# A Mamba-2 block with a gated MLP on one core: squares summed in other groups of chunks, and an earlier split of y

## The edit

TensorE's `squares` matmuls stood in pairs: those of chunks 0 and 1 behind `out_chunk` of chunk 0, those of 2 and 3 behind chunk 2, and so on. They now stand as 0 behind chunk 0, 1 and 2 behind chunk 1, 3 and 4 behind chunk 3, 5 and 6 behind chunk 5, and 7 behind chunk 6. TensorE's wait for the carried part (`e2_off`) moves from before chunk 0 to before the first `squares`. On VectorE, in all groups but the last, `prepare_early` (y_lo of chunk 0, tiles 0 to 6) moves ahead of `gate_last` (the sum and the gating of the last tile), with a wait for VectorE's own `x_ok`.

```diff
                 e.wait_ge(wo_hi_ok, done(n + 1))
                 e.wait_ge(wo_lo_ok, done(n + 1))
-                e.wait_ge(e2_off, done(n + 1))
                 e.wait_ge(y_diag, done(n + 1))
                 for c in range(CH):
                     q = g * CH + c
                     out_chunk(g, q, c, c % 2)
-                    if c % 2 == 0:
-
+                    if c == 0:
+                        e.wait_ge(e2_off, done(n + 1))
                         e.wait_ge(ms_ok, done(q))
                         squares(q, 0)
+                    elif c % 2 == 1 and c < CH - 1:
+                        e.wait_ge(ms_ok, done(q))
+                        squares(q, 1)
+                        squares(q + 1, 0)
+                    elif c == CH - 2:
+                        e.wait_ge(ms_ok, done(q))
                         squares(q + 1, 1)
...
                 y_carried(n)
+                if not last:
+                    e.wait_ge(x_ok, done(m + 1))
+                    prepare_early(g)
                 gate_last(n)
-                if not last:
-                    prepare_early(g)
                 for c in range(CH):
```

## The program it belongs to

```python
y = (Y_diag + Y_off).reshape(b, l + pad, NH, HD) + D_res
y = y[:, :l].reshape(b, l, DIN)                    # DIN = 8192
y = y * jax.nn.silu(gate)
yg = y.reshape(b, l, G, GROUP_SIZE)                # G = 8 groups of 1024
var = jnp.mean(yg * yg, axis=-1, keepdims=True)
y = (yg * jax.lax.rsqrt(var + EPS)).reshape(b, l, DIN) * norm_w
return y @ out_proj_w.T                            # to 512 features
```

## Baseline

| | before |
|---|---|
| median of three runs | 1825.15 us (1824.9 to 1825.88) |
| profiled execution, its own time | 1824.19 us |
| its span | 1822.4 us |
| TensorE matmul busy (PE) | 1764.4 us, 97% |
| VectorE busy (DVE) | 1393.5 us, 76% |
| ScalarE busy (ACT) | 1127.3 us, 62% |
| GpSimd busy (POOL) | 721.7 us, 40% |
| share of the chain that ended last | PE 76%, issue 11%, DVE 7%, POOL 4% |
| mean granted TensorE clock | 0.99 |

### Its profile

The page is one execution under the profiler, slowest core; times in us unless marked ns, Lnnn a source line. Parts: engine busy times, 40 slices in busy tenths (PEclk is TensorE's granted clock), DMA queues, the critical chain, the costliest instruction groups (busy, mean ns, idle before and its releaser), DMA issues.

```text
span 1822.4 us, 32928 instructions
## 1 busy us (share of the span) xinstructions
PE 1764.4 (97%) x10359; PEld 1480.5 (81%) x10359; DVE 1393.5 (76%) x1505; ACT 1127.3 (62%) x2125; POOL 721.7 (40%) x696
## 2 busy tenths in 40 slices
PE   5999999999999999999999999999999999799998
PEld 4788788888888788878888888888887888678877
DVE  6788868886888868886888688877888688874444
ACT  2788638873788458854887378837885488432221
POOL 1266215641456135522653156414661256223310
PEclk8999999999999999999999999999999999799999
DMA  4332113320333023311331123202330233102201
GB/s 142 103 111 104 58 35 105 113 81 6 109 101 116 8 69 121 98 40 51 104 121 58 35 90 111 98 6 86 110 115 17 74 99 107 47 16 78 80 19 41
DMA packets 58054, 140.42 MB, mean 77 GB/s; under 512 B 7120, under 2 KB 18672, under 8 KB 49840
## 3 DMA queue, kind: packets, MB, share of 16 engines
q1 hardware_dynamic: 58032, 140.13, 23.3%
HBM read 137.49 MB, written 2.62 MB: 77 GB/s over the span
## 4 chain that ended last, share of the span: by engine, by line
PE 76%; issue 11%; DVE 7%; POOL 4%; ACT 1%; DMA 0%; DVEq 0%; POOLq 0%; SPq 0%; ACTq 0%
PE pz L432 7%; PE pz L434 7%; PE pz L433 7%; PE px L432 7%; PE px L434 7%; PE px L433 7%; PE pd L508 6%; PE pw L518 4%; PE pw L497 4%; PE pd L531 4%; PE pd L533 4%; PE pd L532 4%; PE pw L488 3%; DVE ysum L1091 2%; DVE u L980 1%
## 5 line engine op out<-in xcount | busy, mean ns | idle before, releaser
L763 ACT ACTIVATE L<-Ab,a_col 128x128 f32<-128x128 f32 x1024 | 306.9, 389 | 13.4 <-POOL a_col L1383 5.7
L980 DVE SCALAR_TENSOR_TENSOR u<-px,convx,u 128x1022 f32<-128x1022 f32 (+2 forms) x216 | 276.2, 1279 | 26.1 <-DVE u L980 10.0
L432 PE MATMUL pz<-hT_hi,wz_hi 128*128 128x512 f32 (+1 forms) x664 | 272.6, 411 | 0.9 <-DVE u L980 0.9
L432 PE MATMUL px<-hT_hi,wx_hi 128*128 128x512 f32 (+1 forms) x664 | 267.5, 403 | 0.9 <-DVE u L980 0.8
L434 PE MATMUL px<-hT_hi,wx_lo 128*128 128x512 f32 (+1 forms) x664 | 261.0, 393 | 0.0
L434 PE MATMUL pz<-hT_hi,wz_lo 128*128 128x512 f32 (+1 forms) x664 | 260.8, 393 | 0.0
L433 PE MATMUL pz<-hT_lo,wz_hi 128*128 128x512 f32 (+1 forms) x664 | 259.7, 391 | 0.0
L433 PE MATMUL px<-hT_lo,wx_hi 128*128 128x512 f32 (+1 forms) x664 | 259.0, 390 | 0.0
L1016 DVE TENSOR_TENSOR L<-L,G 128x1024 f32<-128x1024 f32 x128 | 168.5, 1355 | 89.8 <-ACT L L775 89.8
L531 PE MATMUL pd<-wo_hi,y_hi 128*128 128x512 f32 x512 | 205.1, 401 | 4.1 <-DVE y_lo L1079 4.1
L294 POOL TENSOR_TENSOR xsd<-xs,w_st 128x384 f32<-128x384 f32 x126 | 102.0, 831 | 252.7 <-DVE xs L1022 252.7
(11 more groups left out here) (166 smaller groups left out, 3654.2 us busy)
## 6 DMA issues: line engine op xcount, KB each, us to landing
Ab<-acum_scr SPq DMA_DIRECT2D x64, 1024.0 KB, 4.7
wx_raw<-in_wpair SPq DMA_DIRECT2D x73, 256.0 KB, 3.0
wz_raw<-in_wpair SPq DMA_DIRECT2D x73, 256.0 KB, 3.1
wo_raw<-in_wo SPq DMA_DIRECT2D x64, 256.0 KB, 2.6
wx_raw<-in_w1T SPq DMA_DIRECT2D x10, 256.0 KB, 2.9
wz_raw<-in_w3T SPq DMA_DIRECT2D x10, 256.0 KB, 2.9
wo_raw<-in_w2T SPq DMA_DIRECT2D x10, 256.0 KB, 3.0
y<-in_hT SPq DMA_DIRECT2D x4, 512.0 KB, 6.5
```

The costliest lines, as they stand in the source:

```text
L432: e.matmul(ps[0:rows, b, :], w_hi[:, k, 0:rows], hT_hi[:, k, t], start=(k == 0), stop=False)
L763: a = e.activation(L[:, h, c, :], Ab[:, h, c * P:(c + 1) * P], ACT.Relu, bias=a_col[:, c, h:h + 1], scale=-1.0)
L980: e.scalar_tensor_tensor(u3[:, :, back:LEN], ps[:, :, 0:LEN - back], w(TAPS - 1 - back), u3[:, :, back:LEN], ALU.mult, ALU.add).then_inc(s ...
```

## Forecast, written ahead of the run

The prediction took TensorE (busy 97% of the span) as the bound, following VectorE in each group's tail. Seven tails at +1.0 us, less 2 us in the last group, gave +5 us: 1830 us, range 1822 to 1836.

## On the chip

New time over old: 1.0041, so close to no change.

| | before | after |
|---|---|---|
| median of six runs each | 1825.03 us | 1832.82 us |
| lowest to highest | 1824.47 to 1825.88 | 1831.3 to 1834.26 |
| profiled execution, its own time | 1824.19 us | 1832.29 us |
| its span | 1822.4 us | 1830.5 us |
| PE / DVE / ACT / POOL busy | 1764.4 / 1393.5 / 1127.3 / 721.7 us | 1768.7 / 1393.5 / 1126.7 / 721.6 us |

The kernel is slower by 7.8 us: ratio 1.0041, 95% interval 1.003 to 1.0053. No engine has more work. PE's busy time grows by 4.3 us with the same 10359 matmuls, so some of them ran longer.

The account below looks back on a forecast made before the run.

Parts of the forecast that it names:

- VectorE's chain slides by 1.0 us: Group tails: the early split (1.08 us), now ahead of the last gating product, makes that product and the chain behind 1.0 us later.
- TensorE starts chunk 2 at 412.45 instead of 411.25, chunk 4 at 424.6 instead of 423.47, and a tail costs 1.0 us: Second group's tail: TensorE waits 2 us before chunk 2; nothing later in the tail waits, so the group ends 1.0 us later.
- The 0.58 us wait for the early split: Tails of seven groups: TensorE's wait for the early split of y, 4.1 us in seven, is taken away where it stands.
- The new groups ask for the sums of chunks 2 and 4, and these bind: Group tails: the regrouped squares need `ysum` of chunks 2 and 4 one chunk earlier; these end near 412.15 and 424.3.
- 7 x 1.0 = +7 us: Seven groups, all but the last: each ends 1.0 us later, +7 us in all.
- the clock: TensorE in the tails: a clock falling behind the new 2 us waits would make the kernel slower than forecast; no size given.
- The last group gives 2 us back: Last group, VectorE order kept: chunk 1, before behind a 3.02 us wait, needs only its y_lo; 2 us taken off.

## Review

### Why the prediction was right

The forecast was 1830 us (1822 to 1836), slower with a chance of 0.66. Measured were 1832.82 us against 1825.03 us before.

The main cause of the 7.8 us is the moved split. VectorE's early split of y (1.08 us) was put ahead of the last gating product, on which ScalarE's square, and so every later sum of squares (`ysum`), hangs; TensorE follows that chain through the tail. By the traces this slide is 5.8 us over seven tails, and 2.5 us more were lost because TensorE's granted clock fell behind the longer wait in three of them. With the split moved alone the kernel took 1833.82 us, ratio 1.0045 (1.0028 to 1.0062); with the regrouped squares alone it took 1824.75 us, ratio 0.9996 (0.9987 to 1.0006).

- **VectorE's chain slides by 1.0 us.** Right, and a little smaller: 0.89 us at the first `ysum`, 0.82 us at that of chunk 2. Before, the split filled the time in which ScalarE copied and squared the last tile; now VectorE stands idle there for 0.38 and 0.66 us. The work did not grow (1393.5 us busy in both traces). It moved from a place where its engine would have waited anyway to one where others wait for it.
- **TensorE starts chunk 2 at 412.45 instead of 411.25, chunk 4 at 424.6 instead of 423.47, and a tail costs 1.0 us.** Right, and each some 0.2 us too large. Beside the start of their tails, chunk 2 begins 1.01 us and chunk 4 0.97 us later, and a tail with the full clock costs 0.82 us. The 0.58 us wait for the early split did vanish. It was no gain, because TensorE then came sooner to the next wait for VectorE: 0.54 us for the low part of y (`y_lo`) of chunk 1, which the prediction did not name, then 1.66 us for `ysum` of chunk 2, where it had 2 us.
- **The new groups ask for the sums of chunks 2 and 4, and these bind.** Right. The prediction took both parts of the change together; with the regrouping alone TensorE waited for just these two sums, 1.94 us in a tail with the wait at its head, against 1.91 us before. So the regrouping by itself costs nothing and gives nothing.
- **7 x 1.0 = +7 us.** The seven tails cost 8.3 us. The slide is 7 x 0.82 = 5.8 us of it. The other 2.5 us is the clock, which the prediction named only as a way to come out slower: in three of seven tails the granted clock fell to half (1.2 GHz) behind the 1.66 us wait, seven matmuls in a row took 0.43 us each to the next start instead of 0.23 us, two more were slowed in part, and 1.6 us was lost, of which 0.8 us came back from the next wait. With the wait filled by matmuls whose result is never read no tail had a fallen clock, and the kernel took 1830.15 us (1829.03 to 1832.5) against 1834.32 us (1831.86 to 1835.1) for the full change beside it. The trace agrees on the levels: start-to-start times of 0.43 and 0.23 us are the two. In the middle of the kernel, too, the place differed: the same kernel had three such tails in one execution and four in another.
- **The last group gives 2 us back.** This is the term that was mis-sized. From the start of the last group to the end, the new kernel is only 0.3 us shorter (it enters the group 8.4 us late and ends 8.1 us late). In another execution of the same kernel that stretch was 0.8 us longer than before, and with the regrouping alone 0.2 us longer, so a gain can't be told from what differs between executions. In the first trace chunk 1 does start 2.2 us sooner there, though 0.6 us of that was there before the tail began: the first squares are followed by chunk 1 after 1.53 us (1582.41 to 1583.94), where before the wait alone was 3.02 us. But behind a wait of 2.24 us for `ysum` of chunk 2 the granted clock is 0.67, chunk 2 takes 7.2 us instead of 5.4 us, and when chunk 4 starts only 0.4 us of the gain is left. The old kernel had paid for its own fallen clock in chunk 1; the new one pays in chunk 2. At the end of the tail it is 0.8 us ahead. Then both kernels wait 2.26 us for the last rows of `acc`, and behind that wait the granted clock of the new one is 0.70 and that of the old one 1.00, which costs the new one 1.4 us. Some 0.9 us of it comes back in the MLP, whose steps were 11.73 us apart in this execution and 11.82 us in that of before; in the second execution of the new kernel they were 11.82 us apart too, so this does not come from the change.

So the two misses, 2.5 us more for the clock and 1.7 us less from the last group, add up: 5 + 2.5 + 1.7 = 9.2 us, less 7 x 0.18 = 1.3 us for the slide that was a little smaller, is 7.9 us. These are terms of one profiled execution, whose span is 8.1 us longer; the medians are 7.8 us apart. The forecast was 2.8 us too low. That it came as near as this is not luck: the slide that it put in its sum is the main part of what was measured.

### What to carry to other kernels

A wait that is removed is worth something only if the next wait for the same engine does not end at the same time as before: here the head of each tail won 0.58 us, and the sums two chunks on, on which everything waits, came 0.8 us later. Of an engine that takes its operations in the order of the program, as VectorE does in these traces, ask of each operation what hangs on the one behind it; an operation that nobody urgently waits for belongs behind the one that starts another engine's work, in the time in which its engine would wait for the answer. Moving the point at which a producer is waited for (the regrouping) gains nothing while the producer is the one that is late. A wait that grows from 0.66 to 1.66 us can cost more than its length on TensorE: here the clock fell behind it in three or four of seven tails, at 0.8 us each.

### What the runs showed of the hardware that was not expected

A wait of 1.66 us, in a stretch where TensorE had waited for nothing else but 0.54 us some 6 us before, was followed by half clock in some tails and not in others of the same execution: 3 of 7 in one, 4 of 7 in another, with equal waits to within 0.05 us. Behind waits of 2.29 us (the split moved alone) it was also only 3 of 7. Behind waits of 0.53 to 0.76 us in the seven tails it fell in none, in any of the traces. The 2.26 us wait for `acc` behind the last tail was followed by full clock in the trace of the kernel before, and by half clock at once or within 1 us in those of the other five. What decides between the two was not found. In the third tail the fall lasted about 3.3 us (609.5 to 612.8) and cost 1.6 us of matmul time.
